# A two-layer gated transformer block: the second expert layer's statistics, logits, slot search, transfers and read-back rewritten

## The chip, the cores and the metric

The kernel runs as one launch on one core of a Trainium2 chip. The metric is the device time of that launch in microseconds. Five engines work side by side, each through its own instructions in order: TensorE (PE), VectorE (DVE), ScalarE (ACT), GpSimd (POOL) and SyncE (SP, which only issues DMA). They wait for each other through semaphores.

## The reference, cut to what matters

2048 tokens of 256 values pass through four residual steps. The change touches the last one, a mixture of 8 experts of inner width 176, of which each token takes 2, beside a shared expert:

```python
shared = jax.nn.silu(xf @ w_shared1) @ w_shared2
router_logits = xf @ w_router
routing_probs = jax.nn.softmax(router_logits, axis=-1)
top_k_probs, top_k_idx = jax.lax.top_k(routing_probs, K)
top_k_probs = top_k_probs / jnp.sum(top_k_probs, axis=-1, keepdims=True)
...
    expert_out = jax.nn.silu(xf @ w1[e]) @ w2[e]
    routed = routed + comb[:, e:e + 1] * expert_out
final = (shared + routed).reshape(bs, seq_len, hidden)
...
x = x + jnp.tanh(g_ffn[1]) * _L1_ffn_ref(_layernorm(x, axis=-1), ...)
```

Here `xf` is the layer-normalised residual: mean and variance over the 256 values of each token, then subtract and scale.

## The kernel before

The stages run one behind the other with a barrier of all engines between them: normalisation, attention 0, routing 0, experts 0 (64 of them), attention 1 (its names begin with `b_`), and the second expert layer, `layer1_experts` (names `f_`). The residual `x_all` stays on chip as 16 tiles of 128 tokens (`NT` = 16). The order of the work on each engine is written out by hand; no planner is involved.

**Attention 1** goes through the 16 tiles in a software pipeline. DVE's `step` does, for the tile one ahead, the rotary products (`front`, four L2037 operations, which read what PE put into two PSUM buffers `b_pb` at L1757), then the normalisation of a tile two ahead, the gathered expert rows of a tile three ahead (`combine`, L2005), `scores`, `sums`, and last `add(tl)` (L2066), which writes the tile's residual. PE can refill a `b_pb` buffer only after DVE has read it.

**The second expert layer** does this:
- DVE takes statistics of the 16 tiles (L2461, L2464), ACT the root (L2401), DVE normalises (L2472) into `xn_all`, in four quarters. SP stores `xn_all` to the DRAM tensor `d_xn`.
- PE turns each pair of tiles by four transposes (L2286), ACT copies the result to `xT` (L2405), and PE multiplies it with the router weights, whose 8 columns give the logits (L2276), one pair behind.
- DVE picks the two best experts of each token (L2496 to L2503). PE counts positions within the experts by products with ones (L2313, L2316). DVE computes for each of the 4096 choices its slot among 39 blocks of 128 rows (`N1` = 39, L2507 to L2520).
- The slots are turned into lists of tokens: `onehigh` marks the block of each choice (L2522), POOL multiplies the token's number in (`val`, L2244), `onelow` marks the row (L2526), and PE multiplies `onelow` with `val` (`spread`, L2326). DVE reads the lists (`found`, L2531) and makes two index tables from them, `from_u` and `to_u`.
- PE meanwhile does the shared expert's upward product in 8 pieces of 512 columns (L2298) with ACT's silu behind it (L2421), and after `spread` its downward product in 16 tiles (L2307), which DVE adds to `x_all` (L2548).
- The loop over the 39 blocks: POOL gathers 128 rows by `from_u` (L2250) into one of 16 buffers; PE turns them (L2344), multiplies upward (L2354), turns (L2365) and multiplies downward (L2375); ACT and DVE copy in between; DVE writes the block to one of 8 buffers `f_y` (L2562); POOL scatters it by `to_u` (L2256) to the DRAM tensor `y_rows` (shown as `d_y`). On POOL, 16 gathers go first, then scatters and gathers alternate.
- When all has landed, SP reads the rows back in 8 transfers (L2236), DVE adds each token's two rows with their shares (L2582, 32 operations), and ACT stores the output in 4 transfers (L2444).

## Time and profile before

| | us |
|---|---|
| median of 3 runs | 1089.27 (1086.0 to 1095.93) |
| the profiled execution, its own time | 1090.97 |
| span of its records | 1089.2 |
| attention 1, last operation ends | 916.5 |
| logits ready, DVE begins to select | 942.2 |
| token lists ready (`found`) | 960.0 |
| first gather to last scatter begun | 961.5 to 1063.0 |
| last DVE addition ends | 1085.0 |

All times inside the kernel are counted from the start of the span. PE is busy for 80% of the span, DVE 65%, POOL 49%, ACT 43%. A row names the source line, the engine, the operation, its output and inputs by the program's names with buffer numbers left out, and what ended the idle time in front of it.

### The profile page before, as it was taken

What the parts mean: (1) busy time and instruction counts of PE and PEld (TensorE: products, weight loads), DVE (VectorE), ACT (ScalarE), POOL (GpSimd) and SP (SyncE); (2) the same over time, 40 slices, a digit from 0 to 9 for tenths busy, and PEclk for the clock granted to TensorE, in tenths of its full rate; (3) what the DMA queues carried; (4) which work ended last, traced back from release to release, by engine and by line L of the source; (5) the groups of instructions that cost most, each with busy time, mean ns of one, the idle gap of its engine ahead of it and who ended that gap; (6) DMA issues with size and microseconds to landing.
All of it is one profiled execution on the core that took longest, in us unless ns stands there. A gap on an engine that the chain in (4) does not pass through costs nothing. (4 is left out here: it accounts for less than half of the span.)

```text
span 1089.2 us, 21885 instructions
## 1 busy us (share of the span) xinstructions
PE 868.3 (80%) x6472; PEld 580.2 (53%) x6473; DVE 704.8 (65%) x1671; ACT 472.8 (43%) x964; POOL 534.3 (49%) x671
## 2 busy tenths in 40 slices
PE   1598888888888687765999077999999996999970
PEld 0344444444443443255887055777676684769850
DVE  5368877787886556583776454777777854454434
ACT  1046666666667432212665033455555553213320
POOL 0654453545530010207885647777777631077770
PEclk9999999999999795666999577999999998699995
DMA  4700101010000022176999364334445300123337
GB/s 145 253 17 17 41 21 39 20 35 25 20 22 22 10 78 77 39 218 178 330 323 301 98 199 130 92 83 92 87 88 94 61 12 20 58 64 102 99 101 246
DMA packets 93690, 107.78 MB, mean 99 GB/s; under 512 B 22652, under 2 KB 84245, under 8 KB 93269
## 3 DMA queue, kind: packets, MB, share of 16 engines
q1 hardware_dynamic: 67029, 58.93, 17.5%
q0 software_dynamic: 12960, 35.41, 13.4%
q10 hardware_dynamic: 13632, 12.59, 3.4%
q8 instruction: 36, 0.59, 0.2%
q14 instruction: 33, 0.27, 0.1%
HBM read 77.84 MB, written 26.67 MB: 96 GB/s over the span
## 5 line engine op out<-in xcount | busy, mean ns | idle before, releaser
L714 DVE TENSOR_REDUCE a_top<-a_mx 128x2 f32<-128x512 f32 x256 | 170.3, 683 | 46.7 <-PE a_mx L480 45.1
L634 ACT ACTIVATE a_prob<-a_sc 128x512 f32<-128x512 f32 x256 | 151.4, 602 | 101.4 <-PE a_sc L489 100.8
L1936 POOL DMA_INDIRECT b_rows<-d_y,b_ix x128 | 136.4, 1066 | 53.0 <-issue 32.0
L489 PE MATMUL a_sc<-a_qkT 50*128 50x256 bf16 x512 | 95.6, 279 | 15.3 <-DVE a_top L714 13.1
L480 PE MATMUL a_mx<-a_qkT 48*128 48x256 bf16 x512 | 99.1, 287 | 10.8 <-DVE a_qkT L706 8.3
L542 PE MATMUL a_pv<-a_prob,a_va 128*32 128x256 f32 x1024 | 80.3, 398 | 2.5 <-ACT a_prob L634 0.8
L1757 PE MATMUL b_pb<-b_qc,constants 96*128 96x128 f32 x512 | 70.2, 296 | 12.0 <-ACT b_qn L1867 7.2
L356 POOL TENSOR_TENSOR a_ra<-a_qkv,c_cos 128x256 f32<-128x256 f32 x16 | 11.6, 725 | 132.2 <-DVE a_qkv L701 132.2
L1757 PEld LDWEIGHTS b_pb<-b_qc,constants 96*128 96x128 f32 x512 | 64.9, 206 | 16.8 <-ACT b_qn L1867 9.6
L1268 POOL DMA_INDIRECT e_x<-d_xn,e_ids x64 | 67.0, 1046 | 10.8 <-POOL e_ids L1260 10.5
L489 PEld LDWEIGHTS a_sc<-a_qkT 50*128 50x128 bf16 x512 | 30.1, 95 | 70.0 <-DVE a_top L714 25.6
L1810 PE MATMUL b_pd<-bp,b_u 128*128 128x256 f32 x256 | 61.9, 386 | 1.3 <-ACT b_u L1897 1.2
L1944 POOL TENSOR_TENSOR b_s<-b_s,b_top 128x512 f32<-128x512 f32 x32 | 33.5, 1046 | 55.0 <-DVE b_top L2050 55.0
L2037 DVE TENSOR_TENSOR b_qr<-b_pb,constants 128x512 f32<-128x512 f32 x64 | 44.0, 690 | 19.7 <-PE b_pb L1757 18.1
L1810 PEld LDWEIGHTS b_pd<-bp,b_u 128*128 128x128 f32 x256 | 46.3, 190 | 9.6 <-ACT b_u L1897 4.6
L627 ACT COPY a_qkT<-a_ma 128x1024 bf16<-128x1024 bf16 x32 | 32.3, 1010 | 38.4 <-PE a_ma L437 38.4
L437 PE MATMUL a_ma<-c_identb,a_parts 128*128 128x128 bf16 x512 | 42.7, 232 | 6.5 <-POOL a_parts L383 6.5
L2250 POOL DMA_INDIRECT f_x<-d_xn,f_from_u x39 | 39.6, 1015 | 13.7 <-issue 9.4
L2256 POOL DMA_INDIRECT d_y<-f_y,f_to_u x39 | 39.1, 1003 | 12.2 <-issue 11.0
L437 PEld LDWEIGHTS a_ma<-c_identb,a_parts 128*128 128x128 bf16 x512 | 32.5, 103 | 21.8 <-issue 14.4
L480 PEld LDWEIGHTS a_mx<-a_qkT 48*128 48x128 bf16 x512 | 30.4, 96 | 22.7 <-issue 9.2
L2375 PE MATMUL f_po<-constants,f_hT 128*128 x156 | 40.8, 384 | 1.6 <-DVE f_hT L2556 1.5
(318 smaller groups left out, 2083.9 us busy)
## 6 DMA issues: line engine op xcount, KB each, us to landing
e_gu<-in_gu SPq DMA_DIRECT2D x48, 176.0 KB
d_y<-e_y ACTq DMA_DIRECT2D x64, 128.0 KB
e_dn<-in_dn SPq DMA_DIRECT2D x48, 88.0 KB
ahead_gu<-in_gu SPq DMA_DIRECT2D x16, 176.0 KB
ln_x<-in_x SPq DMA_DIRECT2D x4, 512.0 KB, 5.0
a_xn<-x_all SPq DMA_DIRECT2D x16, 128.0 KB
a_cx<-in_ctx SPq DMA_DIRECT2D x16, 128.0 KB, 2.1
constants<-in_wo SPq DMA_DIRECT2D x1, 2048.0 KB
```

What stands on the lines that cost most here:

```text
L437: mm = pe.transpose(out[:, 2 * j + c, :], parts[tl.par][:, a, g:g + 2, :].rearrange("p h s -> p (h s)"), identb[:])
L480: mm = pe.matmul(mx[h % 2][:, c, :], t[rows, 0, h // 2, c, :], t[rows, 1, h // 2, :, :], start=True, stop=True)
L489: mm = pe.matmul(sc[h % 2][:, c, :], t[rows, 1, h // 2, c, :], t[rows, 0, h // 2, :, :], start=True, stop=True)
L542: mm = pe.matmul(pv[g % 2][32 * j:32 * j + 32, 0, :], va[tl.par][:, c, h, :], prob[h % NPROB][:, c, :], start=(c == 0), stop=(c == 1), ski ...
L634: act.activation(prob[h % NPROB][:], sc[h % 2][:], ACT.Exp, scale=float(HD0) ** -0.5).then_inc(exp_done, 1)
L714: dve.tensor_reduce(top[tl.par][:, h // 2, h % 2, :], mx[h % 2][:], AX.X, ALU.max).then_inc(max_done, 1)
L1268: pool.indirect_dma_start(x[e.par][:], None, xn2, bass.IndirectOffsetOnAxis(ap=ids[e.par][:, 0:1], axis=0), bounds_check=T - 1, oob_is_err ...
L1757: mm = pe.matmul(pb[f % 2][:, j, :], wqr[:, 4 * f + j, :], qc[:], start=True, stop=True)
L1810: mm = pe.matmul(out, u[:, hp].rearrange("p b q -> p (b q)"), bp[:, hp, :], start=(hp == 0), stop=(hp == HP - 1))
L1936: pool.indirect_dma_start(rows[tl.par][:, k, :], None, y_in, bass.IndirectOffsetOnAxis(ap=ix[tl.par][:, k:k + 1], axis=0), bounds_check=NO ...
L2037: dve.tensor_tensor(qr[:, 4 * f:4 * f + 4, :].rearrange("p h (b q) -> p (h b) q", q=S), pb[f % 2][:].rearrange("p h (b q) -> p (h b) q", q=S),
L2375: mm = pe.matmul(po[j % 2][:, 0:D], hT[j % 2][:, m, :], w2[:, bass.ds(e * 2 + m, 1), :].rearrange("p o d -> p (o d)"), start=(m == 0), sto ...
```

## The change

It has five parts, all shown in the diff below.
1. **Statistics.** DVE takes a tile's `bn_stats` inside attention 1, one step after its `add`; behind the last step it does 15 `bn_aggr`, the last tile's `bn_stats` and its `bn_aggr`. The second expert layer starts with one root over all 16 tiles. The tanh of the gate moves behind the logits' copies on ACT.
2. **Logits.** The shared expert's second half of columns (width 176, so 48 of 128 are in use) gets the router's 8 columns at column 64. PE's product for that half gives the logits turned, 8 rows of 512 tokens; ACT copies them to `lT`, and PE turns each tile's 128x8 block by a product with the identity. The 32 products with 8 columns go away. The other four pieces of the upward product follow behind the logits, two ahead of the positions and two behind.
3. **Compares.** `onehigh`, POOL's product and `onelow` (5 operations) become 64 operations of DVE, which compare a 16-bit table with one number per partition.
4. **Transfers.** The 39 gathers and 39 scatters carry no bound on their indices.
5. **Pairs.** The two rows of a token lie side by side in `y_rows` (row 2t+k), so that the read-back takes 8 transfers of 2 tiles with both rows; DVE adds after each, and the output goes out in 8 transfers in place of 4.

```diff
+            def statistics(tl):
+                dve.wait_ge(x3_done, tl.times(1, 1))
+                dve.bn_stats(x3_stats[:, bass.ds(tl.t, 1), :].rearrange("p o k -> p (o k)"), residual(tl)
+                             ).then_inc(stats3_done, 1)
...
@@ -2076,6 +2083,8 @@
                 if tl.before(1):
                     scores(tl.plus(1))
                     sums(tl.plus(1))
+                if tl.after(1):
+                    statistics(tl.plus(-1))
                 add(tl)
...
@@ -2087,6 +2096,12 @@
             combine(Tile(1, 0), range(K0))
             sums(Tile(0, 0))
             attention_steps(dve, step)
+            for t in range(NT - 1):
+                dve.wait_ge(stats3_done, t + 1)
+                dve.bn_aggr(x3_mv[:, t, :], x3_stats[:, t, :]).then_inc(mv3_done, 1)
+            statistics(Tile(NT // 2 - 1, 1))
+            dve.wait_ge(stats3_done, NT)
+            dve.bn_aggr(x3_mv[:, NT - 1, :], x3_stats[:, NT - 1, :]).then_inc(mv3_done, 1)
...
+        LR = P // 2
+        NQ = 2 * 4
+        QT = NT // NQ
...
+        room = sb("room", [P, 2 * NT * D])
+        xn_all = room[:, 0:NT * D].rearrange("p (t d) -> p t d", d=D)
+        xT = room[:, NT * D:].rearrange("p (c n) -> p c n", c=KC)
+        back = room[:].rearrange("p (t k d) -> p t k d", k=TOP1, d=D)
+        lT = sb("lT", [LR + E1, T])
...
-            for q in range(NG):
-                for k in range(2):
-                    at = k * T + q * GT * P
-                    sp.dma_start(back[k][:, GT * q:GT * (q + 1), :], y_rows[at:at + GT * P, :].rearrange("(t p) d -> p t d", p=P)
-                                 ).then_inc(back_in[q], 16)
+            for q in range(NQ):
+                at = TOP1 * q * QT * P
+                sp.dma_start(back[:, QT * q:QT * (q + 1)],
+                             y_rows[at:at + TOP1 * QT * P, :].rearrange("(t p k) d -> p t k d", p=P, k=TOP1)
+                             ).then_inc(back_in[q], 16)
...
         def _(pool):
-            pool.wait_ge(onehigh_done, 1)
-            for k in range(2):
-                tl = slice(k * NT, (k + 1) * NT)
-                pool.tensor_tensor(val[:, tl], onehigh[:, tl], tok_1[:].unsqueeze(2).to_broadcast([P, NT, N1]),
-                                   ALU.mult).then_inc(val_done, 1)
+            pool.tensor_copy(w1[:, :, E1 * I1 + P + LR:E1 * I1 + P + LR + E1], wr[:]).then_inc(wr_placed, 1)
+            pool.tensor_copy(iota_h[:], iota[:]).then_inc(tables_done, 1)
+            pool.tensor_scalar(tens_h[:], iota[:, 0:N1], float(P), None, ALU.mult).then_inc(tables_done, 1)
 
...
                 pool.indirect_dma_start(x[j % NGX][:], None, xn_rows,
-                                        bass.IndirectOffsetOnAxis(ap=from_u[:, j:j + 1], axis=0),
-                                        bounds_check=T - 1, oob_is_err=False).then_inc(x_in[j % NGX], 16)
+                                        bass.IndirectOffsetOnAxis(ap=from_u[:, j:j + 1], axis=0)).then_inc(x_in[j % NGX], 16)
...
             def scatter(j):
                 pool.wait_ge(y_done, j + 1)
                 pool.indirect_dma_start(y_rows, bass.IndirectOffsetOnAxis(ap=to_u[:, j:j + 1], axis=0), y[j % NGY][:],
-                                        None, bounds_check=Y1_ROWS - 1, oob_is_err=False
-                                        ).then_inc(y_sent[j % NGY], 16)
+                                        None).then_inc(y_sent[j % NGY], 16)
...
-            def logits_of(f):
-                pe.wait_ge(xT_done, f + 1)
-                for t in (2 * f, 2 * f + 1):
...
-                if f:
-                    logits_of(f - 1)
-            logits_of(NT // 2 - 1).then_inc(logits_done, 1)
...
+            def shared_up(b, m):
                 cols = slice(E1 * I1 + m * P, E1 * I1 + (m + 1) * P)
                 for c in range(KC):
-                    mm = pe.matmul(ph[m][:], w1[:, c, cols], xT[:, c, b * 512:(b + 1) * 512], start=(c == 0),
+                    mm = pe.matmul(wide[b][:], w1[:, c, cols], xT[:, c, b * 512:(b + 1) * 512], start=(c == 0),
                                    stop=(c == KC - 1))
-                mm.then_inc(sh_up, 1)
+                return mm
...
+            def shared_and_logits(b):
+                pe.wait_ge(xT_done, 2 * b + 2)
+                pe.wait_ge(wr_placed, 1)
+                shared_up(b, 1).then_inc(lT_mm, 1)
+
+            def shared_rest(b):
+                pe.wait_ge(sh_silu, b + 1)
+                shared_up(b, 0).then_inc(sh_up, 1)
 
             def shared_down(t):
-                pe.wait_ge(sh_silu, 2 * (t // 4) + 2)
+                pe.wait_ge(sh_silu, 8)
...
-                    pe.wait_ge(val_done, k + 1)
                     pe.wait_ge(onelow_done, k + 1)
...
-            for s in range(2):
-                shared_up(s)
+            fill(0)
+            fill(1)
+            for b in range(4):
+                if b < 3:
+                    fill(2 * b + 2)
+                    fill(2 * b + 3)
+                shared_and_logits(b)
+            for t in range(NT):
+                pe.wait_ge(lT_done, t // 4 + 1)
+                mm = pe.matmul(logit[:, t, :], lT[LR:LR + E1, t * P:(t + 1) * P], ident[LR:LR + E1, LR:LR + E1],
+                               start=True, stop=True)
+            mm.then_inc(logits_done, 1)
+            for b in range(2):
+                shared_rest(b)
             positions()
-            for s in range(2, 8):
-                shared_up(s)
+            for b in range(2, 4):
+                shared_rest(b)
             spread()
...
         def _(act):
-            act.activation(tg[:], gate[:], ACT.Tanh).then_inc(tanh_done, 1)
...
+            act.activation(std[:], mv[:, :, 1], ACT.Sqrt, bias=eps[:, 0:1]).then_inc(std_done, 1)
...
+            def turned_logits(b):
+                act.wait_ge(lT_mm, b + 1)
+                act.copy(lT[LR:LR + E1, b * 512:(b + 1) * 512], wide[b][LR:LR + E1, :]).then_inc(lT_done, 1)
+
+            def shared_silu(b, m):
+                act.activation(hs[:, m, b * 512:(b + 1) * 512], wide[b][:], ACT.Silu).then_inc(sh_silu, 1)
+
...
+            for b in range(4):
+                if b < 3:
+                    turned_rows(2 * b + 2)
+                    turned_rows(2 * b + 3)
+                turned_logits(b)
+            act.activation(tg[:], gate[:], ACT.Tanh).then_inc(tanh_done, 1)
+            for b in range(4):
+                shared_silu(b, 1)
+            for b in range(4):
+                act.wait_ge(sh_up, b + 1)
+                shared_silu(b, 0)
...
-            for q in range(NG):
-                act.wait_ge(summed, GT * (q + 1))
...
+            for q in range(NQ):
+                act.wait_ge(summed, QT * (q + 1))
+                act.dma_start(out[q * QT * P:(q + 1) * QT * P, :].rearrange("(t p) d -> p t d", p=P),
+                              x3_all[:, QT * q:QT * (q + 1), :]).then_inc(stored, 16)
...
+            dve.wait_ge(std_done, 1)
+            dve.reciprocal(rstd[:], std[:]).then_inc(rstd_done, 1)
+            dve.wait_ge(rstd_done, 1)
+            for t in range(NT):
+                dve.tensor_scalar(xn_all[:, t, :], x3_all[:, t, :], mv[:, t, 0:1], rstd[:, t:t + 1], ALU.subtract,
+                                  ALU.mult).then_inc(xn_done, 1)
...
-            wide = [P, 2 * NT, N1]
-            dve.tensor_tensor(onehigh[:], tens[:].unsqueeze(1).to_broadcast(wide),
-                              high[:].unsqueeze(2).to_broadcast(wide), ALU.is_equal).then_inc(onehigh_done, 1)
+            dve.wait_ge(tables_done, 2)
             for k in range(2):
-                tl = slice(k * NT, (k + 1) * NT)
-                dve.tensor_tensor(onelow[:, tl], iota[:].unsqueeze(1).to_broadcast([P, NT, P]),
-                                  low[:, tl].unsqueeze(2).to_broadcast([P, NT, P]), ALU.is_equal
-                                  ).then_inc(onelow_done, 1)
+                for t in range(NT):
+                    n = k * NT + t
+                    dve.tensor_scalar(val[:, n, :], tens_h[:], high[:, n:n + 1], tok_1[:, t:t + 1], ALU.is_equal,
+                                      ALU.mult)
+                    ins = dve.tensor_scalar(onelow[:, n, :], iota_h[:], low[:, n:n + 1], None, ALU.is_equal)
+                ins.then_inc(onelow_done, 1)
...
-            link(dve.tensor_scalar(second[:], found[:, 1, :], 0.5, float(T), ALU.is_gt, ALU.mult))
+            link(dve.tensor_scalar(second[:], found[:, 1, :], 0.5, -float(TOP1), ALU.is_gt, ALU.add))
             link(dve.scalar_tensor_tensor(nobody[:], both[:], 0.5, dump[:], ALU.is_lt, ALU.mult))
-            link(dve.scalar_tensor_tensor(to[:], both[:], -1.0, second[:], ALU.add, ALU.add))
+            link(dve.scalar_tensor_tensor(to[:], both[:], float(TOP1), second[:], ALU.mult, ALU.add))
...
+            for q in range(NQ):
+                dve.wait_ge(back_in[q], 16)
+                for k in range(TOP1):
+                    for i in range(QT):
+                        t = QT * q + i
                         if k:
                             dve.wait_ge(first_added, t + 1)
-                        dve.scalar_tensor_tensor(x3_all[:, t, :], back[k][:, t, :], share[:, k, t:t + 1],
+                        dve.scalar_tensor_tensor(x3_all[:, t, :], back[:, t, k], share[:, k, t:t + 1],
                                                  x3_all[:, t, :], ALU.mult, ALU.add
                                                  ).then_inc(summed if k else first_added, 1)
```

PE from the last turned pairs of the second expert layer to the positions (`f_turn` is the turned input, `f_lg` the logits, `f_ph` and `f_po` the upward product, `f_selb` the picked experts). Before, its end:

```order
L2286 MATMUL f_turn<-c_ident,f_xn_all 128x128 x4
L2276 MATMUL f_lg<-constants,f_xT 128x8 x4
L2286 MATMUL f_turn<-c_ident,f_xn_all 128x128 x4
L2276 MATMUL f_lg<-constants,f_xT 128x8 x8
L2298 MATMUL f_ph<-f_xT,constants 128x512 x4
L2313 MATMUL f_lg<-f_selb,constants 128x136
```

Now, the whole piece:

```order
L2296 MATMUL f_turn<-c_ident,f_room 128x128 x16
L2302 MATMUL f_ph<-f_room,constants 128x512 x2
L2296 MATMUL f_turn<-c_ident,f_room 128x128 x8
L2302 MATMUL f_ph<-f_room,constants 128x512 x2
L2296 MATMUL f_turn<-c_ident,f_room 128x128 x8
L2302 MATMUL f_po<-f_room,constants 128x512 x4
L2351 MATMUL f_lg<-c_ident,f_lT 128x8 x16
L2302 MATMUL f_ph<-f_room,constants 128x512 x4
L2326 MATMUL f_lg<-f_selb,constants 128x136
```

The logits' products with 8 columns stood behind each pair; now wide products stand between the pairs, and 16 products with 8 columns follow the last of them.

DVE where the slots become lists, before:

```order
L2520 TENSOR_TENSOR f_high<-f_spot,f_low 128x32
L2522 TENSOR_TENSOR f_onehigh<-f_tens,f_high 128x1248
L2526 TENSOR_TENSOR f_onelow<-constants,f_low 128x2048 x2
L2531 COPY f_found<-f_lg 128x78
L2532 TENSOR_TENSOR f_both<-f_found 128x39
```

Now, the first two of 32 pairs:

```order
L2527 TENSOR_TENSOR f_high<-f_spot,f_low 128x32
L2532 TENSOR_SCALAR f_val<-f_tens_h,f_high,f_tok 128x39
L2534 TENSOR_SCALAR f_onelow<-f_iota_h,f_low 128x128
L2532 TENSOR_SCALAR f_val<-f_tens_h,f_high,f_tok 128x39
L2534 TENSOR_SCALAR f_onelow<-f_iota_h,f_low 128x128
```

Three large operations of DVE, and two of POOL that worked beside them, have become 64 small ones on DVE alone.

## Rows read from the trace of the kernel before

**Rows 1.** Chain of waits: two neighbouring blocks, the last scatter (start, length, what).
```profile
1015.61 0.22 PE f_turn L2344 x2
...
1017.51 0.22 PE f_turn L2344 x2
...
1063.03 2.42 DMA d_y<-f_y,f_to_u
```

**Rows 2.** Busy time by stretch: PE, PEld, DVE, ACT, POOL; clock; DMA share; GB/s.
```profile
922.00:942.00 20.00, 20.00 (x97) 19.78 (x97) 8.87 (x41) 6.36 (x11) 0.00 (x0) 0.50 0.30 105
962.00:1064.00 102.00, 90.81 (x524) 77.22 (x524) 41.66 (x102) 28.40 (x80) 78.18 (x78) 0.97 0.33 100
```

**Rows 3.** Waits of attention 1 (us in total, times, longest).
```profile
PEld b_pb L1757 <- DVE b_qr L2037: 1.8, 9, 0.3
```

**Rows 4.** Order of time, from attention 1's end to the first turned pairs.
```profile
916.00 0.48 DVE L2066 SCALAR_TENSOR_TENSOR x_all<-b_pd,b_tg,x_all 128x256 f32<-128x256 f32 x1 [8.16 <-PE b_pd L1810]
917.91 1.06 DVE L2461 BATCH_NORM_STATS2 f_stats<-x_all 128x6 f32<-128x256 f32 x3
918.88 0.36 DVE L2464 BATCH_NORM_AGGREGATE f_mv<-f_stats 128x2 f32<-128x6 f32 x4
919.33 1.28 ACT L2401 ACT_TABLE_LOAD   x1 [1.61 <-DVE f_mv L2464]
921.16 1.38 DVE L2472 TENSOR_SCALAR f_xn_all<-x_all,f_mv,f_rstd 128x256 f32<-128x256 f32 x4
```

**Rows 5.** PE alone: routing's transposes, then logits and upward product of this layer.
```profile
376.46 7.04 PE L844 MATMUL r_turn<-c_ident,x_all 128*128 128x128 f32 x32 [3.45 <-DVE x_all L818]
938.63 3.42 PE L2276 MATMUL f_lg<-constants,f_xT 128*128 128x8 f32 x16
941.90 5.54 PE L2298 MATMUL f_ph<-f_xT,constants 128*128 128x512 f32 x8
947.90 10.55 PE L2298 MATMUL f_ph<-f_xT,constants 128*128 128x512 f32 x24
```

**Rows 6.** Busy time by stretch, columns as in rows 2: clock of the transposes.
```profile
381.00:382.00 1.00, 1.00 (x6) 0.71 (x5) 0.10 (x1) 0.59 (x1) 0.00 (x0) 0.50 0.13 43
382.00:383.00 1.00, 0.98 (x6) 0.78 (x6) 0.00 (x0) 0.68 (x2) 0.00 (x0) 0.76 1.04 352
```

**Rows 7.** Order of time: selection to lists; then DVE's sizes in routing and attention 1.
```profile
942.16 0.29 DVE L2496 TENSOR_REDUCE f_best<-f_lg 128x16 f32<-128x128 f32 x1 [9.96 <-PE f_lg L2276]
948.08 0.29 DVE L2507 TENSOR_TENSOR f_over<-f_lg,f_hits 128x128 f32<-128x128 f32 x1 [2.06 <-PE f_lg L2316]
951.35 1.46 DVE L2522 TENSOR_TENSOR f_onehigh<-f_tens,f_high 128x1248 f16<-128x1248 f32 x1
952.89 6.45 POOL L2244 TENSOR_TENSOR f_val<-f_onehigh,f_tok 128x624 f16<-128x624 f16 x2 [44.28 <-DVE f_onehigh L2522]
960.00 0.24 DVE L2531 COPY f_found<-f_lg 128x78 f32<-128x78 f32 x1 [1.76 <-PE f_lg L2326]
482.16 0.35 DVE L1146 TENSOR_SCALAR r_ev<-r_onee,constants 128x512 f16<-128x512 f16 x1
482.42 0.68 DVE L1139 TENSOR_TENSOR r_onee<-slot,mine 128x512 f16 x1
604.46 1.23 DVE L1985 TENSOR_SCALAR b_mask<-b_apart 128x2048 f32<-128x2048 f32 x1
```

**Rows 8.** POOL's indirect transfers: scatters by line; one in attention 1, order of time.
```profile
L2256 POOLq MOVE  x39: 29/29/29, 981.9 to 1056.7; - x39
L2256 POOL DMA_INDIRECT d_y<-f_y,f_to_u x39: 978/1013/1021, 982.7 to 1063.0; - x39
782.30 1.04 POOL L1936 DMA_INDIRECT b_rows<-d_y,b_ix  x1 [0.16 <-issue]
```

**Rows 9.** Order of time, the end: DVE's first and last additions.
```profile
1070.98 1.67 DVE L2582 SCALAR_TENSOR_TENSOR x_all<-f_xn_all,f_share,x_all 128x256 f32<-128x256 f32 x4 [13.20 <-DMA f_xT<-d_y]
1083.28 1.67 DVE L2582 SCALAR_TENSOR_TENSOR x_all<-f_xT,f_share,x_all 128x256 f32<-128x256 f32 x4
```

89 lines of the change are left out of this document (19 added, 70 removed).

## The prediction, made before the changed kernel was run

> **What bounds the kernel now.** I read the busy time by stretch first, then the chain of waits, then the order of time on each engine and the waits. The change lies in the last layer, from 916.5 to the end, but for one operation per tile in attention 1.
>
> From 962 to 1064 POOL is the bound: its 78 transfers fill the stretch [rows 2]. The 39 scatters with the 23 gathers between them take (1063.03 + 0.98 - 982.7) / 62 = 1.31 us each [rows 8]. PE needs only 1.90 us for a block where it isn't held up (1015.61 to 1017.51, [rows 1]), 74 us for 39 blocks, where POOL needs 102. Ahead of it stands a serial stretch: normalise, turn, logits, DVE's selection from 942.16, positions, slots, lists, `found` at 960.00 [rows 7]. Behind it stands the read-back: the last scatter lands at 1065.45 [rows 1], then load, add, store.
>
> The sum is made against the profiled execution (1090.97 us, span 1089.2). It stands 1.70 above the median of the runs, so I carry the difference over to 1089.27.
>
> **1. Statistics in attention 1.** Fifteen steps of DVE get a `bn_stats` of 0.33 us ahead of `add` ((1.06 - 0.41) / 2, from three in a row, [rows 4]). In the last step DVE idles 8.16 us there [rows 4], so it is hidden. In the middle steps the first rotary product follows `add`, and PE waited 9 times for that product before it could refill the buffer [rows 3]; there the 0.33 us passes to PE, to the later products and to `combine`, unless `combine` waits for gathered rows anyway. Bounds: 0 and 15 x 0.33 = 5.0 us. I take 6 steps, two thirds of the 9 in which PE waited: **+2.0**.
>
> **2. End of attention 1.** The 15 `bn_aggr` stand behind the last `add`, not in DVE's idle time: 15 x 0.09 = 1.35 us (a quarter of 0.36, [rows 4]), then the last statistics with 0.41 + 0.15. The layer starts 2.0 us later. In return only the table load of 1.28 us lies between its start and the root; it began at 919.33 and will begin at about 919.6, and the first normalised tile at 921.55 in place of 921.16 [rows 4]. PE's first turn: **+0.4**.
>
> **3. Logits.** From 922 to 942 PE stood at the lower of its two clock levels, 1.2 GHz (0.50, [rows 2]). At that level a fill of four transposes takes 0.93 us (32 of them in 7.04, the last few faster), a wide piece 3.44, a record of the turning products 0.21 (3.42 / 16); at 2.4 GHz they take 0.5, 1.76 (10.55 / 6) and 0.11 [rows 5]. When the clock rises decides. In routing it rose around 382.5 while PE had run nothing but transposes since 376.46 [rows 5, 6]; I take the same distance from PE's first turn, which puts the rise at 928.4, inside the first wide piece. Then: four fills to 926.05, the piece to 928.95, two fills to 929.9, a piece to 931.65, two fills to 932.6, two pieces to 936.1, 32 records to 939.6, end of pipeline 0.3: 939.9 in place of 942.16 [rows 7], **-2.3**. Bounds: rise at 926, -3.4; no rise before the end, +8.
>
> The Trainium skill (TensorE: Matmul & The Clock Gate, Part 4: PE-mode transpose) says that the full clock does not engage for transposes. By that rule alone the rise would come in the last two wide pieces and the logits 5.7 us later than in my sum. The trace disagrees: routing's clock rose in transposes [rows 5, 6].
>
> **4. Selection and positions.** DVE's selection of 3.9 us is unchanged. Beside it ACT loads two tables (2 x 1.28 us) and does the first silu; PE's two pieces behind that end at about 943.7, as the selection does, so PE comes to the positions in time. Before it came 0.8 us late, behind pieces at the lower clock (2.06 of waiting, [rows 7]). So the positions are ready 3.1 us earlier, and the compares can start at 948.35 in place of 951.35 [rows 7].
>
> **5. Compares.** Before, `onehigh` and POOL's product took from 951.35 to 959.34, 8.0 us, with `onelow` beside them [rows 7]. Now 64 operations stand on DVE. A one-input operation of 2048 columns took 1.23 us [rows 7]: about 0.5 ns per column in 32 bits; for 16 bits I take half. A 16-bit product with one number per partition and 512 columns needed 0.26 us to the next operation's start [rows 7], of which 0.13 are fixed; the normalisation with two numbers and 256 columns (1.38 - 0.41) / 3 = 0.32 [rows 4], of which 0.19 are fixed. So `onelow` costs 0.13 + 0.03, `val` 0.19 + 0.02, a pair 0.37, and 32 pairs 11.85 us: **+3.85**. PE idles ahead of the lists and its clock falls as it did behind attention 1, so the second half of `spread` takes 1.1 us in place of 0.6: **+0.5**. `found` comes at 960.00 - 3.0 + 3.85 + 0.5 = 961.35, **+1.35** for parts 2 to 5. Bounds for the pairs: 8.6 us (0.13 fixed in both) and 14.4 (32-bit rate).
>
> The Trainium skill speaks against this split: VectorE: DVE Perf Modes, in the section on the TRN2 errata, says that many small tiles each pay the latency that a large one pays once, and advises 512 elements or more. The Vector Engine (DVE) Microarchitecture Reference (Measured stream behaviour on trn2) gives about 75 ns fixed. By an estimate from that figure 64 operations take 6.2 us, and the part would be -1.8; the rows' fixed 0.13 and 0.19 are larger.
>
> **6. PE behind the lists.** PE starts the downward product from idling, at the lower clock: the first 5 us go at half speed, +2.5. The first scatter waits for the first block, which came 0.9 ahead of it; the 16 gathers get 0.5 shorter by part 7. Loss at POOL **+1.9** (0 to 2.5).
>
> **7. Transfers without a bound.** None stands in the trace. The MOVE of the bound takes 29 ns [rows 8] and goes away; the work per index may shrink too. Behind another transfer one starts 0.31 us after the end (1.31 - 1.00), behind other work 0.16 [rows 8]. Bounds: 0, since MOVEs ran 6 us ahead of their transfers at the end (the last at 1056.7, its transfer at 1063.0, [rows 8]), and 0.15 per transfer. I take 0.03, the MOVE's own duration, the only row on the bound itself: 62 x 0.03, **-1.9**. At 0.15 PE would be the bound: first block 24.3 us after `found`, 38 x 1.905, last scatter 1.1, together 97.8 in place of 104.0.
>
> **8. Read-back.** The first addition waited for 1 MB, 5.5 us from the last landing [rows 1, 9]; now for 0.5 MB, 1.5 us sooner at the 350 GB/s of routing's loads [rows 6]. Then DVE's 32 additions of 0.40 (1.67 for four, overlapped, [rows 9]), 12.7 us, are nearly the bound: the last ends 1.6 earlier than 1084.95. The last store is half as large, -0.7. **-2.3**, between -0.5 and -4.2.
>
> **Sum:** 2.0 + 1.35 + 1.9 - 1.9 - 2.3 = +1.05, so **1090.3 us**: no change that a measurement of this kernel, which tells about 1% (10.9 us), can show.
>
> **The rivals.**
> - *Transfers shorter by 0.13 us or more*; PE becomes the bound. For: a bound on each of 128 indices is work, and the gap of 0.31 against 0.16. Against: MOVEs that run ahead. Parts 6 and 7 give 97.8 - 104.0 = -6.2 in place of 0: **1084**.
> - *Compares that overlap better*, at the lower bound or below. For: nothing here; against: two spacings [rows 4, 7]. -3 to -6: **1086**.
> - *The clock stays low through the logits*, the slower side. Place: PE between its first turn and the logits. Price: rise only in the last two wide pieces, +5.7, **1096**; no rise before the turning products end, +10.3, **1101**. It decides once the clock rises after 932. For: this stretch stood at 0.50 for 20 us [rows 2]. Against: routing's did rise [rows 6].
> - *Attention pays in every step*: +3.0, **1093**.
>
> **How the numbers follow.** My forecast 0.45, short transfers 0.2, cheap compares 0.1, low clock 0.1, attention in full 0.15. The bounds of parts 1, 5 and 8 add some 4 to 6 us either way, also to the rivals, so the range that leaves 2 in 10 out is **1080 to 1099**. Faster by over 1% needs short transfers, cheap compares and a free attention together: 0.09. Slower by over 1% needs the low clock with the attention in full: 0.08. Within 1%: 0.83.
>
> **What the changed profile would show.** Attention's last `add` at 916.5 (free) to 921.5 (in full), and PE waiting for `b_qr` more than 9 times. PE's clock at 1.00 before 930. Compare pairs 0.37 us apart. `found` some 3.3 us later than 960.0. POOL's transfers 1.28 apart, with up to 2 us of idling ahead of the first scatter. The last addition 17.9 us behind the last landing in place of 19.5. The likeliest failures are part 7, if the software works otherwise without a bound, and part 5, which rests on spacings of other shapes.

## The result, and the profile after

Eighteen runs of each, side by side: 1084.01 us (1077.7 to 1088.4) after the change, 1089.0 us (1083.6 to 1095.9) before it. The ratio is 0.994, its 95% interval 0.9923 to 0.9957. The time lies in the range of 1080 to 1099 and within 1%, but it went down by 5 to 6.5 us where the sum had it up by 1. The profiled execution of after took 1085.08 us, its span 1083.2.

The two traces, cut where the work hands over. "Forecast" is the prediction's term for the same stretch.

| stretch, us | before | after | forecast | change |
|---|---|---|---|---|
| attention 1, first to last `add` | 238.1 | 242.5 | +2.0 | see below |
| last `add` to first normalised tile | 5.2 | 5.0 | +0.4 | -0.2 |
| PE's first turn to the selection | 20.2 | 16.1 | -2.7 | -4.1 |
| selection to first compare | 9.2 | 9.6 | -0.7 | +0.4 |
| first compare to `found` | 8.7 | 12.5 | +4.4 | +3.9 |
| `found` to first gather | 1.5 | 1.0 | 0 | -0.5 |
| first gather to first scatter | 21.2 | 21.4 | +1.9 | +0.2 |
| first scatter to end of the last | 81.3 | 79.3 | -1.9 | -2.1 |
| end of last scatter to the end | 25.2 | 21.7 | -2.3 | -3.5 |

From the last `add` on, 173.2 us became 167.3: -5.9, where the terms for these rows make -0.9 (between the first normalised tile and PE's first turn lie 0.8 us in both). In this one execution attention 1 was 4.5 us longer and what lies ahead of it, the same code in both, 4.7 shorter. Six other profiles with the same attention code take 237.1 to 238.3 us; the last section says what happened in this one.

Order of time of after (start, length, engine, line, operation, idle time in front), answering [rows 4]:

```profile
915.83 0.48 DVE L2068 SCALAR_TENSOR_TENSOR x_all<-b_pd,b_tg,x_all 128x256 f32<-128x256 f32 x1 [11.35 <-PE b_pd L1812]
916.23 1.09 DVE L2101 BATCH_NORM_AGGREGATE x_mv<-x_stats 128x2 f32<-128x6 f32 x15
918.89 1.28 ACT L2420 ACT_TABLE_LOAD   x1 [9.52 <-PEq L98]
920.81 5.26 DVE L2488 TENSOR_SCALAR f_room<-x_all,x_mv,f_rstd 128x256 f32<-128x256 f32 x16
```

The 15 aggregates took 1.09 us, and the table load began 0.44 us ahead of that of before, where it was expected 0.3 behind.

Busy time by stretch of after (PE, PEld, DVE, ACT, POOL; clock; DMA share; GB/s), answering [rows 2, 6]:

```profile
923.50:924.50 1.00, 1.00 (x6) 0.86 (x6) 1.00 (x4) 0.59 (x1) 0.00 (x0) 0.50 1.01 336
924.50:925.50 1.00, 1.00 (x6) 0.84 (x5) 1.00 (x4) 0.74 (x2) 0.00 (x0) 0.72 0.95 346
925.50:926.50 1.00, 1.00 (x4) 0.44 (x3) 1.00 (x9) 0.43 (x1) 0.00 (x0) 1.00 1.01 334
...
936.00:938.00 2.00, 1.59 (x15) 1.50 (x14) 0.29 (x1) 1.97 (x4) 0.00 (x0) 1.00 0.00 0
938.00:940.00 2.00, 1.98 (x3) 0.82 (x4) 1.76 (x7) 1.44 (x3) 0.00 (x0) 0.68 0.00 0
940.00:942.00 2.00, 2.00 (x4) 0.86 (x3) 1.42 (x5) 0.60 (x1) 0.00 (x0) 0.50 0.00 0
```

PE's first turn is at 921.60. The clock rose 3.5 us behind it, at the end of four fills of transposes, and the first wide piece (925.15) ran at 2.4 GHz. It fell again at 938.7, behind 32 products of 8 columns that ended at 937.6.

Order of time, selection to first gather, answering [rows 7]:

```profile
937.71 0.29 DVE L2503 TENSOR_REDUCE f_best<-f_lg 128x16 f32<-128x128 f32 x1 [10.91 <-PE f_lg L2351]
938.02 5.40 PE L2302 MATMUL f_ph<-f_room,constants 128*128 128x512 f32 x8 [0.43 <-ACT f_hs L2432]
944.06 0.29 DVE L2514 TENSOR_TENSOR f_over<-f_lg,f_hits 128x128 f32<-128x128 f32 x1 [2.50 <-PE f_lg L2329]
947.33 0.30 DVE L2532 TENSOR_SCALAR f_val<-f_tens_h,f_high,f_tok 128x39 f16<-128x39 f16 x1
947.54 0.25 DVE L2534 TENSOR_SCALAR f_onelow<-f_iota_h,f_low 128x128 f16<-128x128 f16 x1
947.70 0.29 DVE L2532 TENSOR_SCALAR f_val<-f_tens_h,f_high,f_tok 128x39 f16<-128x39 f16 x1
...
959.09 0.72 PE L2338 MATMUL f_lg<-f_val,f_onelow 128*128 128x39 f16 x16 [5.09 <-DVE f_onelow L2534]
959.84 0.24 DVE L2538 COPY f_found<-f_lg 128x78 f32<-128x78 f32 x1 [0.81 <-PE f_lg L2338]
960.80 1.04 POOL L2270 DMA_INDIRECT f_x<-d_xn,f_from_u  x1 [41.14 <-DVE f_from_u L2540]
```

The pairs of compares follow each other at 0.36 us (947.33, 947.70), as forecast. The pieces ahead of the positions took 5.40 us for 8 records, where the two pieces ahead of the turning products had taken 3.60 at the full clock (from 930.33), and DVE waited 2.50 us for the positions, not 2.06.

POOL's transfers by line (shortest, median, longest in ns; first and last start), answering [rows 8], and the end in order of time, answering [rows 9]:

```profile
L2270 POOL DMA_INDIRECT f_x<-d_xn,f_from_u x39: 942/970/1044, 960.8 to 1040.1; - x39
L2275 POOL DMA_INDIRECT d_y<-f_y,f_to_u x39: 971/988/1008, 982.2 to 1060.5; - x39
```

```profile
1062.98 4.07 SPq L2257 DMA_DIRECT2D f_room<-d_y  x8
1066.92 12.76 DVE L2589 SCALAR_TENSOR_TENSOR x_all<-f_room,f_share,x_all 128x256 f32<-128x256 f32 x32 [11.51 <-DMA f_room<-d_y]
1068.62 11.47 ACTq L2469 DMA_DIRECT2D out<-x_all  x8
```

A scatter's record is 25 ns shorter and the MOVEs are gone. DVE's 32 additions take 12.76 us without a gap, where they took 13.97.

### The profile page after: what moved, and what is told of

Read it like the earlier page. It is cut to its first block and busy times, and to the rows that moved or that the text cites. A ratio compares the mean times of both kernels' runs of the same rounds, so it can differ in the third digit from the quotient of the medians.

```text
span 1083.2 us, 21831 instructions
## 1 busy us (share of the span) xinstructions
PE 853.2 (79%) x6441; PEld 565.7 (52%) x6441; DVE 707.1 (65%) x1729; ACT 475.3 (44%) x966; POOL 523.2 (48%) x672
## 5 line engine op out<-in xcount | busy, mean ns | idle before, releaser
L1268 POOL DMA_INDIRECT e_x<-d_xn,e_ids x64 | 66.1, 1033 | 10.8 <-POOL e_ids L1260 10.5
L1812 PE MATMUL b_pd<-bp,b_u 128*128 128x256 f32 x256 | 64.5, 398 | 1.3 <-ACT b_u L1899 1.2
L2039 DVE TENSOR_TENSOR b_qr<-b_pb,constants 128x512 f32<-128x512 f32 x64 | 43.1, 688 | 16.6 <-PE b_pb L1759 16.0
L437 PEld LDWEIGHTS a_ma<-c_identb,a_parts 128*128 128x128 bf16 x512 | 32.5, 103 | 21.5 <-issue 14.1
L2452 ACT COPY f_rT<-f_turn 128x256 f32<-128x256 f32 x39 | 14.5, 372 | 65.5 <-PE f_turn L2368 65.3
```

The costliest lines, as they stand in the source:

```text
L437: mm = pe.transpose(out[:, 2 * j + c, :], parts[tl.par][:, a, g:g + 2, :].rearrange("p h s -> p (h s)"), identb[:])
L1268: pool.indirect_dma_start(x[e.par][:], None, xn2, bass.IndirectOffsetOnAxis(ap=ids[e.par][:, 0:1], axis=0), bounds_check=T - 1, oob_is_err ...
L1812: mm = pe.matmul(out, u[:, hp].rearrange("p b q -> p (b q)"), bp[:, hp, :], start=(hp == 0), stop=(hp == HP - 1))
```

## The experiments

One profile is one execution, and executions of the changed kernel differ by up to 11 us in the times above. So the local distances decide, each read from one profile. The times are medians of 5 to 12 runs, and the ratios are to the kernel before in the same round, whose median was 1089.0 (`bounds_kept`, `old_compares`, `reads_apart`, `stats_four`), 1089.8 (`narrow_logits`, `one_piece`, `early_down`, `wide_16`) or 1091.2 us (`all_four`). `stats_none`, `stats_two` and `late_down` ran once and are read by distances alone.

**1. Is the transfers' gain the bound's? (`bounds_kept`)**

```diff
-  bass.IndirectOffsetOnAxis(ap=from_u[:, j:j + 1], axis=0)).then_inc(x_in[j % NGX], 16)
+  bass.IndirectOffsetOnAxis(ap=from_u[:, j:j + 1], axis=0),
+  bounds_check=T - 1, oob_is_err=False).then_inc(x_in[j % NGX], 16)      # the scatters likewise
```

> The changed kernel with the bound given to its 78 transfers again. Theory (the trace of the changed kernel): a scatter and the gather behind it lie 1.279 us apart where the bound made it 1.312, so 62 of them get 2.1 us longer, and the first gather starts 1.0 us behind its last input in place of 0.3, +0.6: 1084.0 + 2.7 = 1086.7. The longer gathers ahead of the first scatter hide in POOL's 1.6 us of idling. Rival (the MOVE of the bound runs ahead and costs nothing, and the shorter distance has another cause): distance stays 1.279, time 1084.0.

Measured: 1085.7 us, ratio to before 0.9958 (0.9934 to 0.9982). First scatter to the end of the last 81.5 us in place of 79.3, first gather 1.50 behind `found` in place of 0.96. Lines and order of time:

```profile
L2270 POOLq MOVE  x39: 29/29/38, 958.8 to 1024.2; - x39
L2270 POOL DMA_INDIRECT f_x<-d_xn,f_from_u x39: 997/1027/1100, 959.6 to 1040.5; - x39
...
959.57 1.10 POOL L2270 DMA_INDIRECT f_x<-d_xn,f_from_u  x1 [41.82 <-DVE f_from_u L2542]
```

By these rows the theory holds: -2.2 and -0.5 come from the bound. The time of 1085.7, between the 1086.7 of the theory and the 1084.0 of the rival, would not decide. The pause between two transfers is 0.30 us with and without it; it is the records that are shorter (a gather 1027 against 970 ns).

**2. What do the scalar compares cost? (`old_compares`)**

```diff
-                    dve.tensor_scalar(val[:, n, :], tens_h[:], high[:, n:n + 1], tok_1[:, t:t + 1], ALU.is_equal, ALU.mult)
-                    ins = dve.tensor_scalar(onelow[:, n, :], iota_h[:], low[:, n:n + 1], None, ALU.is_equal)
+            ...    # onehigh (DVE), its product with tok_1 (POOL), two wide onelow (DVE), as before the change
```

> The changed kernel with the compares of the kernel before: one wide compare of the high part on VectorE, its product on GpSimd, two wide compares of the low part on VectorE. Theory (the scalar compares are a loss of their own, hidden in the sum by other gains): from the first compare to the copy of the lists 8.7 us in place of 12.5, so 1084.0 - 3.8 = 1080.2. Rival (TensorE, which now idles there at its lower clock, or the wait of POOL for the first block takes it back): found comes sooner, the first scatter does not, 1083 to 1084.

Measured: 1079.0 us, ratio 0.9878 (0.9851 to 0.9905), faster than the changed kernel (their intervals lie apart). Order of time:

```profile
946.13 1.46 DVE L2533 TENSOR_TENSOR f_onehigh<-f_tens,f_high 128x1248 f16<-128x1248 f32 x1
947.51 5.52 DVE L2537 TENSOR_TENSOR f_onelow<-constants,f_low 128x2048 f16<-128x2048 f32 x2
...
954.92 0.24 DVE L2542 COPY f_found<-f_lg 128x78 f32<-128x78 f32 x1 [1.90 <-PE f_lg L2342]
```

8.8 us in place of 12.5, and the first scatter as far behind the first gather as it was (21.45). The scalar compares are a loss of 3.7 us inside a change that wins.

**3. What does the paired read-back bring? (`reads_apart`)** The read-back, the row numbers and the stores are those of before:

```diff
-                sp.dma_start(back[:, QT * q:QT * (q + 1)],
-                             y_rows[at:at + TOP1 * QT * P, :].rearrange("(t p k) d -> p t k d", p=P, k=TOP1)
-                             ).then_inc(back_in[q], 16)
+                for k in range(2):
+                    at = k * T + q * GT * P
+                    sp.dma_start(back[k][:, GT * q:GT * (q + 1), :], y_rows[at:at + GT * P, :].rearrange("(t p) d -> p t d", p=P)
+                                 ).then_inc(back_in[q], 16)
```

> The changed kernel with the read-back of the kernel before: rows of the two experts apart, eight loads of 512 KB in two streams, four stores. Theory (the profile after): +3.5 us, 1087.5, of it 1.5 in the first addition (5.4 us behind the first load in place of 3.9), 1.0 in VectorE's waits between the groups, 0.7 in the last store. Rival (my sum): +2.3, 1086.3, with the additions without waits between them. Rows decide between these two.

Measured: 1085.7 us, ratio 0.9958 (0.9935 to 0.9981).

```profile
1065.17 12.97 DVE L2589 SCALAR_TENSOR_TENSOR x_all<-f_room,f_share,x_all 128x256 f32<-128x256 f32 x32 [13.03 <-DMA f_room<-d_y]
1068.46 10.10 ACTq L2469 DMA_DIRECT2D out<-x_all  x4
```

The last scatter ended at 1058.18, the span at 1082.4: 24.2 us, 2.5 more than with pairs. Of it 1.55 lie ahead of the first addition (6.99 against 5.44), 0.2 in DVE's waits (12.97 against 12.76), 0.7 behind the last addition. The rival, the sum's own -2.3, was nearer; the 1.0 us of waits between groups in the trace of before isn't a property of the separate rows. It is one profile without pairs, though: in the twelve profiles with them this stretch varies from 21.5 to 22.7 us, and the additions from 12.8 to 13.8, so the pairs are worth 1.5 to 2.7 us.

**4. What do statistics in attention 1 cost? (`stats_four`, `stats_two`, `stats_none`)** The extra ones write to a spare place:

```diff
                 dve.bn_stats(x3_stats[:, bass.ds(tl.t, 1), :].rearrange("p o k -> p (o k)"), residual(tl)
                              ).then_inc(stats3_done, 1)
+                for more in range(3):      # stats_two: range(1); stats_none: none in a step, 15 behind the last one
+                    dve.bn_stats(x3_more[:, more, :], residual(tl))
```

> The changed kernel with four statistics instructions in place of one in each of the 15 steps of the second attention: three more, 3 x 0.33 us of VectorE a step, 15 us in all. They write a spare place. Theory (the statistics lie in VectorE's idle time): no more than 1 us, 1084 to 1085. Rival (my sum: 6 of 15 steps pass them on): +6, 1090. Second rival (every step pays): +15, 1099. A time well above 1084 would not show that a single one is paid; a time at 1084 would show that it is free.

> The changed kernel with two statistics instructions in each of the 15 steps. With four a step grew from 16.5 to 17.5 us, by as much as three of them take (0.98), and with one it was what it is without. Theory (a step has about 0.33 us to spare, what is beyond passes in full): two give 16.85 us a step, the last addition 5 us later behind the first. Rival (the steps have more to spare, and four are too many for another reason): 16.5 us a step.

> The changed kernel with the second attention left without statistics: 15 of the 16 statistics stand behind its last addition, ahead of the aggregates. Read by the distances of the 16 additions, not by its time. Theory (a single statistics instruction a step is free): the distances of the additions stay at 16.2 to 16.8 us, and the layer starts 15 x 0.33 = 5.0 us later behind the last addition. Rival (6 of 15 steps pay 0.33): the last addition comes 2 us sooner behind the first.

Measured, by the distances of the additions, from the second to the fifteenth (13 of them), and by the mean of the eight in the middle:

| statistics in a step | 13 distances, us | one in the middle |
|---|---|---|
| none (before; `stats_none`) | 211.2; 210.4 | 16.6; 16.5 |
| one (`old_compares`) | 210.9 | 16.5 |
| two | 214.4 | 16.8 |
| four | 223.0 | 17.4 |

One is free within what these rows can tell, the second costs 0.26 us a step of its 0.33, and the third and fourth pass in full (8.6 us over 13 steps); `stats_four` took 1102.0 us (ratio 1.0078), 18 more than the changed kernel, so its expectation of at most 1 us was wrong. In `stats_none` the layer's first tile came 9.9 us behind the last `add` in place of 5.0. What hides the first one shows in the same tile of both traces, of before and of after, in order of time:

```profile
778.68 0.48 DVE L2066 SCALAR_TENSOR_TENSOR x_all<-b_pd,b_tg,x_all 128x256 f32 x1
779.34 1.49 DVE L2037 TENSOR_TENSOR b_qr<-b_pb,constants 128x512 f32<-128x512 f32 x2 [0.17 <-PE b_pb L1757]
...
783.72 0.48 DVE L2005 SCALAR_TENSOR_TENSOR b_moe<-b_rows,wk,b_x_old 128x256 f32<-128x256 f32 x1 [0.28 <-DMA b_rows<-d_y,b_ix]
```

```profile
775.33 0.47 DVE L2068 SCALAR_TENSOR_TENSOR x_all<-b_pd,b_tg,x_all 128x256 f32 x1
775.71 1.28 DVE L2039 TENSOR_TENSOR b_qr<-b_pb,constants 128x512 f32<-128x512 f32 x2
...
779.79 0.49 DVE L2007 SCALAR_TENSOR_TENSOR b_moe<-b_rows,wk,b_x_old 128x256 f32<-128x256 f32 x1
```

Counted from DVE's last reciprocal ahead of `add` (778.56 in before, 774.63 in after), `add` starts 0.6 us later in after, the first rotary product 0.3 later, and `combine` at the same 5.16 us. Two waits of DVE are gone: 0.17 us for PE ahead of the first rotary product, and 0.28 us for the gathered rows. Not every step has the second one. The waits between 700 and 910, of before and of after (us in total, times, longest):

```profile
DVE b_moe L2005 <- DMA b_rows<-d_y,b_ix: 2.0, 6, 0.4
```

```profile
DVE b_moe L2007 <- DMA b_rows<-d_y,b_ix: 0.2, 1, 0.2
PEld b_pb L1759 <- DVE b_qr L2039: 4.4, 12, 0.5
```

PE's wait for the rotary products, on which the prediction rested, did grow, from 1.8 us in 9 waits [rows 3] to 4.4 in 12, and the steps still take what they took. The two covers account for this tile; what hides the statistics in the steps without a wait for rows was not followed.

**5. What held the clock down before? (`narrow_logits`)**

```diff
+            for f in range(NT // 2):
+                fill(f)
+                if f:
+                    logits_of(f - 1)      # 32 products of 8 columns, as before the change
+            logits_of(NT // 2 - 1).then_inc(logits_done, 1)
```

> The changed kernel with the logits of the kernel before: a narrow product of 8 columns behind each fill of turns, from the router's weights, in place of the spare columns and the turning back; the shared pieces follow. Everything else, the finished statistics above all, as in the changed kernel. Theory (the narrow products kept TensorE's clock at 1.2 GHz, not the wait for statistics): clock 0.50 from the first turn to the last logit, 8 fills x 0.93 + 64 records x 0.21 = 21 us in place of 16.2, so 1084.0 + 4.8 = 1088.8. Rival (the clock rises 3.3 us behind the first turn whatever stands there, and the kernel before lost it to pauses between its quarters): 3.3 + 4 x 0.5 + 64 x 0.11 = 12.4 us, 1080.2.

Measured: 1087.2 us, ratio 0.9974 (0.9952 to 0.9997). First turn to selection 20.2 us, as before the change. Busy time by stretch:

```profile
922.00:930.00 8.00, 8.00 (x41) 8.00 (x40) 2.59 (x14) 1.78 (x4) 0.00 (x0) 0.50 0.65 219
930.00:940.00 10.00, 10.00 (x48) 9.86 (x48) 0.33 (x2) 4.53 (x6) 0.00 (x0) 0.50 0.00 0
```

PE has no pause in these 18 us, all statistics are done, and the clock stays at 1.2 GHz. So it was this mixture of transposes and products of 8 columns, and not the wait for statistics, that went with the low clock, and the 4 us of the logits come from the wide pieces in their place.

**6. One piece ahead of the positions (`one_piece`)**

```diff
-            for b in range(2):
-                shared_rest(b)
+            shared_rest(0)
             positions()
-            for b in range(2, 4):
+            for b in range(1, 4):
                 shared_rest(b)
```

> The changed kernel with one shared piece ahead of the positions product in place of two. Theory (the positions waited 1.8 us behind the second piece, which ran at the lower clock): positions 1.3 to 1.8 us sooner, 1084.0 - 1.5 = 1082.5, and the two pieces moved end in TensorE's idle time beside the compares. Rival (TensorE is on the path there anyway, or the clock falls further): 1084.0.

Measured: 1083.7 us, ratio 0.9944 (0.9921 to 0.9966).

```profile
945.22 0.29 DVE L2513 TENSOR_TENSOR f_over<-f_lg,f_hits 128x128 f32<-128x128 f32 x1 [1.12 <-PE f_lg L2329]
```

4.97 us from the selection's start to `f_over` in place of 6.35: 1.4 us, as expected. Within the times it can't be told.

**7. What does the first scatter wait for? (`early_down`, `late_down`)** In the first, four shared downward steps go into PE's idle time beside the compares, each to its own bank; in the second, the last four go behind the loop:

```diff
+                    for t in (range(0, 4), range(4, 4))[k]:      # early_down, in spread
+                        shared_down(t)
...
-            for t in range(NT):
+            for t in range(12):                                  # late_down
                 shared_down(t)
...
+            pe.wait_ge(y_done, N1)                               # late_down, behind the loop
+            for t in range(12, NT):
+                shared_down(t)
```

> The changed kernel with four of the 16 steps of the shared downward product ahead of the lists, in TensorE's idle time beside the compares, each in a bank of its own. Theory (the first scatter waits for TensorE's first block, and TensorE's steps cost 0.88 us each): the first block 2 to 3 us sooner, POOL's 1.4 to 1.6 us of idling ahead of the first scatter goes, 1084.0 - 1.5 = 1082.5. Rival (the first block waits for something else, VectorE's list arithmetic and additions): first scatter where it was, 1084.0.

> The changed kernel with the last four of the 16 steps of the shared downward product, and their additions, behind TensorE's loop over the blocks, where it has been idle for 12 us. Theory (the first scatter waits for TensorE's and VectorE's 16 steps of 0.88 us, which start when the list arithmetic is done): first block 3.5 us sooner, POOL's pause of 1.3 to 1.6 us ahead of the first scatter falls to 0.3, so the first scatter comes 20.1 us behind the first gather in place of 21.4. Rival (it waits for the gathered rows or the list of experts): no change.

Measured: `early_down` 1084.3 us, ratio 0.995 (0.993 to 0.997). In order of time, PE's fifth step and POOL's first scatter:

```profile
962.16 2.47 PE L2324 MATMUL f_po<-constants,f_hs 128*128 128x256 f32 x5 [3.36 <-DVE x_all L2561]
...
981.01 1.01 POOL L2279 DMA_INDIRECT d_y<-f_y,f_to_u  x1 [1.40 <-DVE f_y L2575]
```

PE waits 3.36 us for DVE, which does the list arithmetic first, and comes back at the lower clock; the first scatter stays 21.2 us behind the first gather. `late_down`:

```profile
977.09 0.42 DVE L2576 COPY f_y<-f_po 128x256 f32<-128x256 f32 x1 [0.45 <-PE f_po L2399]
...
980.59 1.01 POOL L2275 DMA_INDIRECT d_y<-f_y,f_to_u  x1 [0.30 <-issue]
...
1053.86 3.77 PE L2320 MATMUL f_po<-constants,f_hs 128*128 128x256 f32 x16 [0.52 <-DVE f_y L2576]
```

First block 17.1 us behind the first gather in place of 20.6, first scatter 20.15 in place of 21.4, and the moved steps end at 1057.6, 3.9 us before the read-back begins. So the chain is DVE's list arithmetic, then about 0.88 us for each step (3.5 us for the four that were moved).

**8. Compares in 16 bits (`wide_16`)**

```diff
+                link(dve.tensor_tensor(hit[:, k], tens_h[:], high_h[:, tl].unsqueeze(1).to_broadcast(wide_n), ALU.is_equal))
+                dve.tensor_tensor(val[:, k], hit[:, k], tok_h[:].unsqueeze(1).to_broadcast(wide_n), ALU.mult)
+                dve.tensor_tensor(onelow[:, k], iota_h[:], low_h[:, tl].unsqueeze(1).to_broadcast(wide_p), ALU.is_equal
+                                  ).then_inc(onelow_done, 1)      # tile innermost: wide_n = [P, N1, NT], wide_p = [P, P, NT]
```

> The changed kernel with its 64 scalar compares replaced by six wide ones, in which every operand has 16 bits and a step of 1 in its innermost dimension: the tables are spread over the tiles ahead of time, the tile is the innermost dimension. Theory (a wide compare of 2048 columns at the 1.06 ns of the kernel before's onehigh, halved for 16 bits: 1.1 us, one of 624 columns 0.4): 2 x (0.4 + 0.4 + 1.1) + fixed = 4.2 us in place of 11.7, found 7.5 us sooner, minus up to 1 for TensorE, whose shared pieces now end behind the first half: 1084.0 - 6.5 = 1077.5. Rival (no gain from 16 bits): 7.7 us, found 4 us sooner, 1080. Second rival (TensorE reads weights with a step of 16 more slowly, or its first block doesn't come sooner): 1082 or more.

Measured: 1078.9 us, ratio 0.9898 (0.9876 to 0.992).

```profile
948.67 0.48 DVE L2537 TENSOR_TENSOR f_hit<-f_tens_h,f_high_h 128x624 f16<-128x624 f16 x1
...
949.59 1.22 DVE L2539 TENSOR_TENSOR f_onelow<-f_iota_h,f_low_h 128x2048 f16<-128x2048 f16 x1
...
952.91 1.44 PE L2341 MATMUL f_lg<-f_val,f_onelow 128*128 128x39 f16 x16 [0.58 <-DVE f_onelow L2539]
954.39 0.24 DVE L2543 COPY f_found<-f_lg 128x78 f32<-128x78 f32 x1 [1.54 <-PE f_lg L2341]
```

5.7 us from the first compare to `found` in place of 12.5, with 0.2 more ahead of it for two 16-bit numbers: 6.6 us less than in the changed kernel, as forecast. PE's product takes 1.44 us where it took 0.72, with operands read at a step of 16; in `all_four` it takes as long with the clock at 1.00. PE's first turn comes 1.2 us behind the first normalised tile in place of 0.8. The Trainium skill (VectorE: DVE Perf Modes, What auto-detection actually checks) says that an operation takes the doubled mode if every tensor has 16 bits and a step of 1; the trace agrees, with 1.22 us for 2048 columns here against 5.52 for two of this size with 32-bit inputs in `old_compares`, beside POOL. In the times `wide_16` is no faster than `old_compares` (0.9898 against 0.9878). The two profiles differ by 5.0 us from the last `add` on, but 2.1 of it is the clock, which rose late in that profile of `old_compares`; of the other 3 us the times show nothing, and why stays open.

**9. All of it (`all_four`)**: `wide_16`, `one_piece`, `late_down`, and the 15 aggregates ahead of the last `add` in place of behind it.

```diff
+                if tl.t is not None and isinstance(tl.t, int) and tl.t == NT - 1:
+                    for t in range(NT - 1):
+                        dve.wait_ge(stats3_done, t + 1)
+                        dve.bn_aggr(x3_mv[:, t, :], x3_stats[:, t, :]).then_inc(mv3_done, 1)
                 add(tl)
```

> The changed kernel with four edits together: wide 16-bit compares, one shared piece ahead of the positions, the 15 aggregates ahead of the last addition of attention, in VectorE's idle time, and the last four shared downward steps behind the loop. Theory (serial stretches add up): wide_16's 1078.9, less 1.4 (positions), 1.0 (aggregates) and 1.2 (first scatter): 1075.3. Rival (what one saves ahead of the lists, TensorE's three pieces behind the positions take back): 1077 to 1079.

Measured: 1073.0 us (1071.9 to 1078.1), ratio to before 0.9839 (0.982 to 0.9857). From the last `add` to the end 159.4 us: 7.9 less than after, 13.8 less than before. The first tile comes 4.1 us behind the last `add` (5.0 with the aggregates there), `found` 5.8 behind the first compare, the first scatter 20.1 behind the first gather. This version is faster than both kernels, beyond the intervals of both ratios.

## Why the prediction missed

The sum said +1.05 us and the kernel became 5.0 us faster, so the direction was wrong. Three items came out in size: pairs of compares 0.36 us apart for 0.37; transfers -2.1 for -1.9; read-back -2.5 by experiment for -2.3. Three steps failed to the dear side by 5.5 us together: statistics that 6 steps were to pass on (parts 1 and 2), a loss at POOL ahead of the first scatter (part 6), and the late rise of the clock (part 3). Without that the sum is -4.4. One failed to the cheap side by 1.1 (part 4).

**Parts 1 and 2, +2.4 forecast, about 0 measured.** The step "I take 6 steps, two thirds of the 9 in which PE waited" took a wait as a sign that time added to its releaser passes through. Over 13 distances one statistics instruction can't be told from none. From the first to the last `add` six profiles with it have a mean of 237.75 us, two without 237.4. The sign that the part named came, PE waited longer and oftener for the rotary products, and it cost nothing. Of the two waits that took the 0.33 us up where it was followed (experiment 4), the part had named one, for gathered rows, and didn't look how long it is, 0.28 us; the other, 0.17 us for PE ahead of the first rotary product, it didn't have. Part 2's +0.4 was -0.2.

**Part 6, +1.9 forecast, +0.2 measured.** PE did start the downward product at the lower clock, as said (0.50 up to 962). But in the trace of before there stood a cover that I hadn't read. In order of time:

```profile
963.32 12.62 PE L2307 MATMUL f_po<-constants,f_hs 128*128 128x256 f32 x56 [1.53 <-DVE x_all L2548]
```

Behind two tiles PE waited 1.53 us for DVE to get through the list arithmetic. The half-speed tiles used up this wait and nothing more: DVE's third shared addition starts 4.46 us behind `found` and its last one 15.97, in before and in after alike. Nor were the 0.9 us by which the first block came ahead of the first scatter a reserve: in after, where POOL stood waiting for the block, the scatter still began 0.8 us behind its end. `early_down` and `late_down` show the same from two sides: what counts there is when DVE is free, and how many steps follow.

**Part 3, -2.7 forecast from the first turn, -4.1 measured.** The direction and the cause were right, the rise of the clock was put 6.0 us behind the first turn, the distance of one other stage. It came after 3.2 to 4.2 us in eight of the twelve profiles with wide pieces. In `old_compares`, `early_down`, `stats_none` and `stats_four` it came after 5.1 to 6.3, and from the first turn to the selection it took 18.1 to 18.2 us. Busy time of `early_down`, first turn at 918.12:

```profile
922.00:924.00 2.00, 2.00 (x3) 0.75 (x3) 1.28 (x10) 0.57 (x1) 0.00 (x0) 0.50 1.01 336
924.00:926.00 2.00, 2.00 (x11) 1.23 (x10) 0.00 (x0) 1.02 (x2) 0.00 (x0) 0.92 0.90 316
```

So the number taken was the late end of what occurs. The rival of a clock that stays low through the logits didn't come. The Trainium skill (TensorE: Matmul & The Clock Gate, Part 4: PE-mode transpose) says that the full clock doesn't engage for transposes. The trace disagrees: in after PE ran nothing but transposes from its first turn until 925.1, and the rise falls into the row 924.50 to 925.50.

**Part 4, -0.7 forecast, +0.4 measured.** The one miss to the other side. "PE comes to the positions in time" took the pieces at full clock; the clock fell behind the narrow turning products, as the rows from 938 to 942 show, and the second piece held the positions back. `one_piece` gives 1.4 us back.

**Part 5, +3.85 for the compares: right.** For `found` the price was +4.35, and +3.9 came: the last `spread` took 0.72 us, not 1.1. The Trainium skill's advice against many small tiles (VectorE: DVE Perf Modes, the TRN2 errata) fits: `old_compares` wins 3.7 us back. The prediction's estimate of 6.2 us, from the 75 ns fixed per instruction that the Trainium skill gives elsewhere (Vector Engine (DVE) Microarchitecture Reference, Measured stream behaviour on trn2), doesn't: the 64 took 11.7 us.

**Part 7: the size right by luck, the reason wrong.** The 0.03 us was the MOVE's own duration. What went is 25 to 57 ns of each transfer's record, and 0.5 us ahead of the first gather, which the sum lacked.

**Part 8** was forecast at -2.3; undoing it gave 2.5. The trace says -3.5, since the additions of before waited 1.0 us longer than those of `reads_apart` for their loads.

Together, from the last `add` on and with 2.5 for the read-back: -0.2 - 4.1 + 0.4 + 3.9 - 0.5 + 0.2 - 2.1 - 2.5 = -4.9, and attention at 0 to +0.4. The medians say -5.0, the ratio -6.5. The -4.1 in it is the early rise of the clock; where it rose late, in four of the twelve profiles, it is about -2. So the close agreement of the two sums is in part chance.

## What to carry to other kernels

Before a delay is charged, read the next waits on the same engine and their length: 0.33 us went into waits of 0.17 and 0.28, half-speed products into a wait of 1.53 for VectorE. A small total can hold a gain and a loss; undo each part alone and read the local distances: the change saved 5.0 us with a loss of 3.7 in the compares inside it. Wide 16-bit compares with a step of 1 took 4.2 us where per-tile scalar ones took 11.7.

## What the runs showed of the hardware

**A clock fall inside attention 1's last step.** PE waits there 1.07 and 0.66 us for POOL. In some executions of the same code the clock falls at these pauses, in others not. PE in order of time, after and then `bounds_kept`:

```profile
904.52 1.09 PE L1794 MATMUL b_pd<-c_ident,b_p 128*128 128x128 f32 x4 [0.66 <-POOL b_p L1955]
...
909.42 6.37 PE L1812 MATMUL b_pd<-bp,b_u 128*128 128x256 f32 x16 [1.16 <-ACT b_u L1899]
```

```profile
906.57 0.66 PE L1794 MATMUL b_pd<-c_ident,b_p 128*128 128x128 f32 x4 [0.66 <-POOL b_p L1955]
...
910.16 3.72 PE L1812 MATMUL b_pd<-bp,b_u 128*128 128x256 f32 x16 [1.16 <-ACT b_u L1899]
```

From the 15th to the 16th `add` it takes 12.3 us with the fall (after, `wide_16`, `one_piece`, `all_four`), 10.5 in `stats_four`, where the clock fell later in the step, and 8.0 to 8.6 in the other nine profiles. That is the 4 us of the first table. It may be part of the spread between runs; no run here shows how large a part.

**The clock and the products of 8 columns.** In all twelve profiles with the wide pieces the clock fell to 1.2 GHz with the 32 products of 8 columns that turn the logits back: in four (`old_compares`, `early_down`, `stats_none`, `stats_four`) in their midst, while PE had no pause, in eight 0.9 to 1.4 us behind the last of them. In `narrow_logits` it didn't rise before the last product of 8 columns.

**A bound on an indirect transfer** costs 25 ns (scatter) to 57 ns (gather) of GpSimd's time each, and 0.5 us at the first transfer behind the write of its indices (before and `bounds_kept` against after).
